# First attention of a two-layer gated cross-attention kernel: where the softmax is divided, and which engine makes the high parts

## The diff under test

The probabilities stay undivided. One reciprocal over the eight sums of a set replaces four of two sums each. TensorE multiplies the reciprocals, broadcast to 32 columns, with the identity, which spreads them over the layout of the set's result in the other half of its bank; ScalarE copies them out, and VectorE multiplies the result by them where it copied it before. The inverse of a single item's sums and GpSimd's multiplication stay only in the second attention. ScalarE evicts a projection of queries or keys once; GpSimd makes the signed high part from it and then adds. The lag of the transposes falls from 11 steps to 5, the output product moves from step 46 to 42, and the projections to other steps.

```diff
     bias0 = sb("bias0", [P, 2, QUADS])
     stack_sign = sb("stack_sign", [P, 2])
-    scale0 = sb("scale0", [P, 2])
-    high_bias0 = sb("high_bias0", [P, 2, QUADS])
     bv0, bo0 = sb("bv0", [P, D]), sb("bo0", [P, D])
...
     full0 = [acc[:, :, :].rearrange("p t d -> p (t d)"), ctx_values[:, :]]
     high0 = ctx_split[:, 0, :, :]
+    spread_den = sb("spread_den", [P, 2, SEQ])
     nmax = sb("nmax", [P, ITEMS, 2])
     den, rden = sb("den", [P, ITEMS, 2]), sb("rden", [P, ITEMS, 2])
...
             eng.wait_ge(att.s.turned_act, FIRST + it * total + n_act)
-    units0 = [("q", 0, 27), ("k", 0, 29), ("q", 1, 32), ("k", 1, 35), ("q", 2, 39), ("k", 2, 41),
-              ("q", 3, 43), ("k", 3, 45), ("v", 0, 47)]
+    units0 = [("q", 0, 27), ("k", 0, 29), ("q", 1, 32), ("k", 1, 34), ("q", 2, 37), ("k", 2, 39), ("v", 0, 41),
+              ("q", 3, 44), ("k", 3, 47)]
     att0 = Attention(
         sems["attn0"], per_bank=QUAD, chunks=QUADS, cols=[(0, SEQ), (SEQ, SEQ)],
         p=p0, pt=pt0, ctx=ctx0, wo=wo0, bo=bo0, gate=gate[:, 0:1],
         units=units0,
-        act_parts={"q": 2, "k": 2, "v": 0}, dve_parts={"q": 0, "k": 0, "v": 1},
+        act_parts={"q": 1, "k": 1, "v": 0}, dve_parts={"q": 0, "k": 0, "v": 1},
         turned_by_act=(5, 7, 9, 11, 13, 15, 19, 23, 27, 31),
-        pbuf=PBUF0, invert=6, lag=11, wo_step=46)
+        pbuf=PBUF0, invert=QUAD + 1, lag=5, wo_step=42)
     att1 = Attention(
         sems["attn1"], per_bank=2, chunks=PAIRS, cols=[(0, P), (P, SEQ)],
         p=p1, pt=pt1, ctx=ctx1, wo=wo1, bo=bo1, gate=gate[:, 1:2],
...
             def step_of(it, step, items, ahead):
                 n = step - att.invert
-                if 0 <= n < items:
+                if att is att1 and 0 <= n < items:
                     pool.wait_ge(s.inverted, FIRST + it * ITEMS + n + 1)
                     buf, slot = n % att.pbuf, n % ITEMS
-                    parts = [(0, 2, SEQ)] if att is att0 else [(0, 1, P), (1, 1, SEQ)]
-                    for qt, tiles, wd in parts:
-                        lo = att.cols[qt][0]
-                        pn = att.p[:, buf, lo:lo + tiles * wd].rearrange("p (q k) -> p q k", q=tiles)
-                        inv = rden[:, slot, qt:qt + tiles].unsqueeze(2).to_broadcast([P, tiles, wd])
+                    for qt, (lo, wd) in enumerate(att.cols):
+                        pn = att.p[:, buf, lo:lo + wd]
+                        inv = rden[:, slot, qt:qt + 1].to_broadcast([P, wd])
                         ins = pool.tensor_tensor(pn, pn, inv, ALU.mult)
                     ins.then_inc(s.normed, 1)
                 if step == LN_STATS:
...
                     if ahead is not None:
                         pool.wait_ge(s.scores, FIRST + it * ITEMS + (u.block + 1) * att.block_items)
-                    pool.tensor_tensor((qs0 if u.what == "q" else ks0)[:, u.block, :], full0[u.qk_after % 2],
+                    is_k = int(u.what == "k")
+                    pool.tensor_tensor(high0[:, u.qk_after % 2, :], full0[u.qk_after % 2],
+                                       stack_sign[:, is_k:is_k + 1].to_broadcast([P, GROUP]), ALU.mult)\
+                        .then_inc(s.signed, 1)
+                    pool.wait_ge(s.signed, FIRST + group * att.n_qk + u.qk_after)
+                    pool.tensor_tensor((ks0 if is_k else qs0)[:, u.block, :], full0[u.qk_after % 2],
                                        high0[:, u.qk_after % 2, :].bitcast(F32), ALU.add).then_inc(s.stacked, 1)
             if att is att1:
                 split_keys_context(0)
                 split_values_context(0)
+            else:
+                pool.wait_ge(first_in, 16 * 7)
             stack(0, -1, None)
             rotated(pool, att, nxt, step_of)
...
                 out = bank[TURN_BANK + n % 2]
                 if not (isinstance(it, int) and it == 0 and n < 2):
                     wait_turned_out(pe, att, it, n - 2)
-                pe.wait_ge(s.normed, FIRST + it * ITEMS + n + 1)
+                if att is att0:
+                    pe.wait_ge(s.exped, FIRST + it * 2 * ITEMS + 2 * (n + 1))
+                else:
+                    pe.wait_ge(s.normed, FIRST + it * ITEMS + n + 1)
                 col = 0
                 for kt in range(2):
                     for qt in range(2):
...
                             col += P
                 ins.then_inc(s.turned, 1)
+            def spread(it, c):
+
+                pe.wait_ge(s.inverted, FIRST + it * att.sets + c + 1)
+                slot = c * QUAD % ITEMS
+                for qt in range(2):
+                    for i in range(QUAD):
+                        pe.matmul(bank[PV_BANK][32 * i:32 * i + 32, SEQ + qt * P:SEQ + (qt + 1) * P],
+                                  rden[:, slot + i, qt:qt + 1].to_broadcast([P, 32]), ident[:, :], start=True, stop=True)
+
             def values(it, c):
                 first = c * att.per_bank
                 b, h = att.place(first)
...
                 pe.wait_ge(s.ctx_out, FIRST + it * att.sets + c)
                 unit_ready(att.unit_of("v", h // att.per_bank // 2 * 2 + b if att is att1 else 0), group)
                 if att is att0:
+                    spread(it, c)
                     for kt in range(2):
                         for i in range(QUAD):
                             n = first + i
...
                     act.wait_ge(s.stacked, FIRST + group * att.n_qk + max(0, u.qk_after - 2))
                     act.activation(full0[u.qk_after % 2], src[:, :], ACT.Identity, bias=bias0[:, is_k, u.block:u.block + 1],
                                    scale=1.0 if is_k else float(HD0) ** -0.5).then_inc(s.proj_act, 1)
-                    act.activation(high0[:, u.qk_after % 2, :], src[:, :], ACT.Identity,
-                                   bias=high_bias0[:, is_k, u.block:u.block + 1],
-                                   scale=scale0[:, is_k:is_k + 1]).then_inc(s.proj_act, 1)
                 elif u.what == "q":
                     if used is not None:
                         act.wait_ge(s.scores, FIRST + used[0])
...
             def step_of(it, step, items, ahead):
                 if 0 <= step - att.lag < items:
                     turned_out(it, step - att.lag)
+                c = set_at(att, step - 1)
+                if att is att0 and c is not None and c * att.per_bank < items:
+                    spread_out(it, c)
                 if step == LN_OUT:
                     ln(ahead[0], 7, ahead[1], (s.proj, (it + 1) * n_units))
...
                     split_x(nxt, 0, None)
                 elif step == LN_OUT and att is att1:
                     split_x(s, it + 1, None)
+
+            def spread_out(it, c):
+                act.wait_ge(s.pv, FIRST + it * att.sets + c + 1)
+                act.activation(spread_den[:, c % 2, :], bank[PV_BANK][:, SEQ:2 * SEQ], ACT.Copy).then_inc(s.spread_out, 1)
             def project_outs(it, step, ahead):
                 units, group = units_at(att, it, step, ahead)
...
                 slot, group = n % ITEMS, it + n // ITEMS
                 dve.wait_ge(s.exped, FIRST + it * 2 * ITEMS + 2 * (n + 1))
-                if att is att1:
-
-                    b = att.place(n)[0]
-                    dve.tensor_tensor(den[:, slot, :], den[:, slot, :], no_key_den[:, group * SEQS + b, :], ALU.add)\
-                       .then_inc(s.den_chain, 1)
-                    dve.wait_ge(s.den_chain, FIRST + it * ITEMS + n + 1)
+                b = att.place(n)[0]
+                dve.tensor_tensor(den[:, slot, :], den[:, slot, :], no_key_den[:, group * SEQS + b, :], ALU.add)\
+                   .then_inc(s.den_chain, 1)
+                dve.wait_ge(s.den_chain, FIRST + it * ITEMS + n + 1)
                 dve.reciprocal(rden[:, slot, :], den[:, slot, :]).then_inc(s.inverted, 1)
+
+            def invert_set(it, c):
+
+                slot = c * QUAD % ITEMS
+                dve.wait_ge(s.exped, FIRST + it * 2 * ITEMS + 2 * (c + 1) * QUAD)
+                dve.reciprocal(rden[:, slot:slot + QUAD, :], den[:, slot:slot + QUAD, :]).then_inc(s.inverted, 1)
             def mask_scores(it, n):
...
                 j, b = divmod(c % att.sets, SEQS)
                 out, src = att.ctx[:, j, b * SEQ:(b + 1) * SEQ], bank[PV_BANK][:, 0:SEQ]
                 if att is att0:
-                    ins = dve.tensor_copy(out, src)
+                    dve.wait_ge(s.spread_out, FIRST + it * att.sets + c + 1)
+                    ins = dve.tensor_tensor(out, src, spread_den[:, c % 2, :], ALU.mult)
                 else:
                     ins = dve.tensor_scalar(out, src, bv1[:, j:j + 1], None, ALU.add)
...
                 if step < items:
                     dve.wait_ge(s.scores, FIRST + it * ITEMS + step + 1)
-                if 0 <= step - att.invert < items:
+                if att is att0:
+                    n = step - att.lag
+                    if 0 <= n < items and n % QUAD == QUAD - 1:
+                        invert_set(it, n // QUAD)
```

(11 more changed lines are left out.)

## The computation

```python
x = x + tanh(g_xattn[0]) * L0_xattn(layernorm(x), ctx, ctx, mask)   # the change is in here
x = x + tanh(g_ffn[0])   * L0_ffn(layernorm(x))                     # 8 experts, top 2, and a shared one
x = x + tanh(g_xattn[1]) * L1_xattn(layernorm(x), ctx, ctx, lens)
x = x + tanh(g_ffn[1])   * L1_ffn(layernorm(x))                     # 16 experts, top 4, and a shared one

# L0_xattn
Q, K, V = heads(queries @ W_q + b_q), heads(keys @ W_k + b_k), heads(values @ W_v + b_v)
scores = where(mask, -1e9, einsum('bhqd,bhkd->bhqk', Q, K) / sqrt(8))
probs  = softmax(scores, axis=-1)
ctx    = einsum('bhqk,bhkd->bhqd', probs, V)
out    = ctx @ W_o + b_o
```

## Baseline

| what | value |
|---|---|
| median of three runs | 1100.71 us |
| profiled execution, its time | 1101.71 us |
| its span | 1099.9 us |
| mean granted TensorE clock | 0.957 |
| PE busy | 990.8 us (90%) |
| DVE busy | 712.7 us (65%) |
| ACT busy | 567.4 us (52%) |
| POOL busy | 384.8 us (35%) |
| L483 on POOL, both attentions | 255.9 us in 384 |
| share of the chain that ended last | PE 73%, DVE 19%, issue 4%, ACT 2%, POOL 1% |

### Its profile

The page is one execution under the profiler, slowest core; times in us unless marked ns, Lnnn a source line. Parts: engine busy times, 40 slices in busy tenths (PEclk is TensorE's granted clock), DMA queues, the critical chain, the costliest instruction groups (busy, mean ns, idle before and its releaser), DMA issues.

```text
span 1099.9 us, 21195 instructions
## 1 busy us (share of the span) xinstructions
PE 990.8 (90%) x7288; PEld 790.8 (72%) x7288; DVE 712.7 (65%) x2722; ACT 567.4 (52%) x1565; POOL 384.8 (35%) x515
## 2 busy tenths in 40 slices
PE   4788888979999999999799899899778999999997
PEld 1455555658899999997577577577567888878886
DVE  2698787885232323327986886877875866758665
ACT  4898797974434343438665575566613223232221
POOL 3778686865600000202653643643725000000000
PEclk9699797989999999999999899899989999999999
DMA  7000000001000000000000000500000000000000
GB/s 265 20 2 11 1 33 1 2 1 69 1 1 1 1 1 1 1 1 11 1 2 1 11 2 1 205 1 2 1 1 1 1 11 1 1 11 1 11 1 10
DMA packets 10041, 19.26 MB, mean 18 GB/s; under 512 B 2512, under 2 KB 7632, under 8 KB 9168
## 3 DMA queue, kind: packets, MB, share of 16 engines
q1 hardware_dynamic: 9936, 17.91, 4.6%
HBM read 16.86 MB, written 1.05 MB: 16 GB/s over the span
## 4 chain that ended last, share of the span: by engine, by line
PE 73%; DVE 19%; issue 4%; ACT 2%; POOL 1%; DMA 0%; SPq 0%; DVEq 0%; ACTq 0%
PE bank L798 11%; PE bank L594 9%; PE bank L595 8%; PE bank L596 8%; PE bank L692 7%; PE bank L706 7%; DVE p L1227 5%; PE bank L860 4%; PE bank L765 3%; PE bank L865 3%; PE bank L731 3%; PE bank L645 3%; PE bank L723 2%; DVE acc L1330 2%; DVE den L1216 1%
## 5 line engine op out<-in xcount | busy, mean ns | idle before, releaser
L483 POOL TENSOR_TENSOR p<-p,rden 128x512 f32<-128x512 f32 (+2 forms) x384 | 255.9, 689 | 212.0 <-DVE rden L1219 211.7
L959 ACT ACTIVATE p<-p,nmax 128x256 f32<-128x256 f32 (+1 forms) x512 | 241.0, 478 | 66.0 <-DVE nmax L1227 65.9
L1330 DVE SCALAR_TENSOR_TENSOR acc<-bank,combine,acc 128x128 f32<-128x128 f32 x384 | 108.2, 343 | 169.9 <-PE bank L798 119.1
L1227 DVE CUSTOM_DVE_ANT_0 p<-bank,mask 128x256 f32<-128x256 f32 (+1 forms) x512 | 174.5, 378 | 5.5 <-issue 5.5
L1042 ACT ACTIVATE silu<-bank 128x512 f32<-128x512 f32 x108 | 64.4, 598 | 182.4 <-PE bank L596 182.1
L706 PE MATMUL bank<-ident,p 128*128 128x128 f32 x896 | 149.7, 299 | 7.9 <-issue 6.0
L1009 ACT ACTIVATE hidden<-bank 128x512 f32<-128x512 f32 x144 | 84.8, 598 | 106.7 <-PE bank L596 100.3
L706 PEld LDWEIGHTS bank<-ident,p 128*128 128x128 f32 x896 | 110.3, 151 | 40.1 <-issue 22.9
L798 PEld LDWEIGHTS bank<-w,hidden 128*128 128x128 f32 x1152 | 134.0, 192 | 2.7
L798 PE MATMUL bank<-w,hidden 128*128 128x128 f32 x1152 | 134.2, 275 | 0.0
L467 POOL TENSOR_TENSOR rstd<-vareps,minus_half 128x4 f32<-128x4 f32 x16 | 16.2, 1013 | 326.4 <-DVE vareps L1087 326.4
(11 more groups left out here) (154 smaller groups left out, 1742.3 us busy)
## 6 DMA issues: line engine op xcount, KB each, us to landing
w<-in_w SPq DMA_DIRECT2D x2, 2304.0 KB, 13.2
ctxT<-in_ctxT SPq DMA_DIRECT2D x8, 256.0 KB, 3.4
wgate<-in_wgate SPq DMA_DIRECT2D x1, 1728.0 KB, 8.4
wup<-in_wup SPq DMA_DIRECT2D x1, 1728.0 KB, 12.0
wdown<-in_wdown SPq DMA_DIRECT2D x1, 1728.0 KB, 15.2
wqkv<-in_wqkv SPq DMA_DIRECT2D x1, 1536.0 KB, 6.5
out<-resid SPq DMA_DIRECT2D x4, 256.0 KB, 2.3
resid<-in_x SPq DMA_DIRECT2D x1, 768.0 KB, 6.2
```

Of the source, the lines that this page charges most:

```text
L483: ins = pool.tensor_tensor(pn, pn, inv, ALU.mult)
L959: act.activation(pn, pn, ACT.Exp, bias=nmax[:, n % ITEMS, qt:qt + 1], scale=-1.0, accum_out=den[:, n % ITEMS, qt:qt + 1]).then_inc(s.exped, 1)
L1227: ins = dve.tensor_tensor_reduce(att.p[:, n % att.pbuf, lo:lo + wd], src[:, lo:lo + wd], mask, -1.0, -2 * NEG, ALU.add, ALU.min, accum_out ...
L1330: ins = dve.scalar_tensor_tensor(out=acc[:, t, :], in0=bank[b][:, t * D:(t + 1) * D], scalar=combine[:, t, out - 1:out], in1=acc[:, t, :], ...
```

## Measured

Run time went up by 1.8%.

| kernel | median | spread of the runs | ratio to before, 95% interval |
|---|---|---|---|
| before | 1100.12 us (4 runs) | 1098.65 to 1103.41 | |
| changed | 1118.67 us (4 runs) | 1116.95 to 1128.97 | 1.0184 [1.0117, 1.025] |

The changed kernel is slower by 18.6 us by the medians; the ratio is that of the means, in which the longest run, 1128.97 us, weighs more. 1089 us, range 1070 to 1104, was predicted. The profiled execution has a span of 1115.7 us at a mean granted clock of 0.968.

A forecast was written before the change was run, and what follows sets the result against it. No single engine was taken to bound the first attention: ScalarE, VectorE and TensorE at low clock each fill some stretches. The terms -12 -3 -4 +3 +2 +2 = -12 gave 1089 us, range 1070 to 1104.

The forecast's parts named there:

- That VectorE would wait every fourth step, for 2 us in all: First attention: VectorE waits every fourth step for ScalarE's spread copy, can't run six steps ahead of the exponentials; 2 us lost.
- The slower outcome named in advance: ScalarE waits for TensorE, VectorE for ScalarE, half a microsecond each in 32 sets; near 1108 us; slower by over 0.5%: 0.16.
- ScalarE: 25 us of evictions go, 13 us of copies come, 12 us gained on the path: First attention: 32 high-part evictions removed, 32 spread copies at 0.4 us added; net 12 us gained, nearly all on the path.
- VectorE: 15 us of reciprocals go, 3 us gained: First attention: 128 reciprocals go, 32 come, 15 us less; VectorE bounds only part of its stretches, so 3 us gained.
- GpSimd would lose 3 us at the start: Start of the first attention: each unit passes through two GpSimd operations, 1.0 plus 1.3 us, where ScalarE paced it; 3 us lost.
- TensorE's 256 small matmuls: 9 us, 2 of them exposed: First attention: 256 added matmuls at half of 73 ns give 9 us; low clock stretches expose perhaps 2 us.
- The shorter lag: 4 us, from the last group alone: Lag from exponentials to transposes falls from 11 steps to 5; last group has six fewer items to turn; 4 us gained.
- The clock: First attention: in a third kind of stretch the granted clock falls to 0.51 and TensorE has 11.07 of 12 us.

## Looking back

### Why the prediction was wrong

The main cause of the 18.6 us is one wait. Once in every set of four items VectorE has to scale the result by a copy that ScalarE makes, and ScalarE makes it behind its exponentials and behind a copy of transposed probabilities that itself waits for TensorE. Until then VectorE doesn't start the next mask, and TensorE doesn't get to the next scores. With VectorE multiplying by a constant tile in the same place, without this wait, and with ScalarE's copy still made at its place, the kernel took 1092.2 us instead of 1118.7; with VectorE's multiplication put two steps later in its program, where ScalarE was done in 30 of the 32 sets, it took 1092.8 us. Both are faster than the 1100.1 us of before (0.9928 and 0.9934). The wait costs 26 us.

That the change without the wait comes near the 1089 us of the forecast is in good part luck. With the late multiplication, but with the transposes 11 steps behind the scores and the projections and the output product at the steps of before, the kernel took 1132.6 us. So all the rest of the change, the division after the product and the high parts on GpSimd, for which a gain of 10 us was forecast, costs 32.5 us in the old places, and the new places give 39.9 us back, where 4 were forecast. Two large errors nearly cancel. Where the 32.5 us come from is open: the mean clock of the attention is 0.89 in that run and in the kernel before alike. Its trace shows TensorE late, with VectorE waiting 57.7 us for scores between 25 and 235 us (24.7 before) and ScalarE 27.7 us for transposes (15.4 before).

Point by point:

- **That VectorE would wait every fourth step, for 2 us in all.** This is the step that failed: the mechanism was named and its size was wrong by more than ten times. The trace of the changed kernel shows 29 waits, 25.6 us in the whole attention, 0.88 us each, and the kernel takes 26 us less without them. So the kernel lost about as much as VectorE waited, with what the clock adds (last point) in it. The program of this kernel fits that: it has two banks of scores, and TensorE waits for VectorE's masks before it refills them. TensorE's wait for masks between 25 and 235 us is 33.6 us (21.7 before, first rows below), and ScalarE's exponentials wait 19.0 us for VectorE there (10.2 before). Without the wait for ScalarE the two are 21.3 and 12.8 us.
- **The slower outcome named in advance** was that ScalarE waits for TensorE and VectorE for ScalarE in every set, with 0.5 us lost in 32 sets on each of two engines, to 1108 us, at a chance of 0.16 for any slower outcome. It happened, and larger. Its own terms don't give 1108: 0.5 us in 32 sets is 16 us an engine, which added to 1089 makes 1105 us for one engine and 1121 for both, and 1118.7 was measured.
- **ScalarE: 25 us of evictions go, 13 us of copies come, 12 us gained on the path.** The sizes hold: 25.0 us went and 32 copies of 0.376 us came. The gain was to be on the path because ScalarE was full in those stretches. From 74 to 86 us it is now busy for 10.66 us of 12 where it had been for 11.99, and without the wait for 10.91: it no longer fills the stretch, with the wait or without. What the 12 us were worth by themselves no run shows. Made by ScalarE again, the high parts cost 18.1 us more than by GpSimd (1136.8 against 1118.7 us), so, with the wait in the kernel, this part of the change is worth more than was said of it.
- **VectorE: 15 us of reciprocals go, 3 us gained.** The size holds: 128 reciprocals of 0.160 us became 32 of 0.202 us, 13.9 us less. The multiplication costs what the plain copy did (0.425 against 0.417 us), and the layer norm's 24 scalings take 9.7 us where they took 13.1, which wasn't forecast. What this is worth on the path no run shows.
- **GpSimd would lose 3 us at the start.** Its eighth stacked projection began at 34.7 us and not at 33.3: 1.4 us of delay, the sign right; no run measures what it costs.
- **TensorE's 256 small matmuls: 9 us, 2 of them exposed.** The price was less than half of what it is. The row it was taken from counts 16 records for the 8 matmuls of a set, and the new matmuls also leave two records each (7800 matmul instructions, 7288 before): the trace has 23.9 us in 512 records. With 248 of them left out the kernel took 5.9 us less, while VectorE's wait for ScalarE grew from 25.6 to 27.8 us, so how much of the matmuls lies on the path isn't cleanly measured.
- **The shorter lag: 4 us, from the last group alone.** With the lag, the output product and the projections in their old places the changed kernel took 1147.5 us, 28.8 more. This term was right in sign and far too small, and it is not one of the last group: with the late multiplication in both, the distance from one group to the next is 65.1 us in the old places and 56.6 in the new. Why the old places are that slow with the new work is open; the three parts of the schedule were not taken apart, and the size may belong to all three together.
- **The clock.** Its fall was read as a property of certain stretches. It also depends on the waits. Before, it fell in each group, to 0.89 in the mean of the phase; in the changed kernel it is 0.92; with the same work and the multiplication two steps later 1.00, in the profiled execution of each. In the changed kernel TensorE was busy for 0.36 us of the 2 us from 60 us on, and ran at half clock (1.2 GHz) after it (last rows below), eight transposes then taking 1.97 us where they take 1.09. The wait just before that fall, 1.66 us, was for the layer norm on VectorE and not for a mask; in the next group TensorE waited 2.27 us for a mask before the clock fell. With the late multiplication the longest waits of the two kinds are 0.9 and 1.2 us. The clock doesn't explain why the changed kernel is slower than the one before, which was at half clock for longer (a stretch at half clock takes half its length off the mean, so 0.11 x 2 x 239 us = 53 us, against 0.08 x 2 x 258 us = 41 us). It can be part of the 26 us of the wait: at most half of 41 us, and how much was not separated. The Trainium skill, "TensorE: Matmul & The Clock Gate", section "HAM oscillation", says of a matmul kernel that waits for DMA between its bursts that such a wait puts TensorE back to its slow clock, and that the next burst starts there. This trace agrees, with waits for VectorE in the place of DMA: 0.50 is granted from 62 us on, after the row with 0.36 us of work.

TensorE's waits for masks between 25 and 235 us (us in all, times, longest), of the kernel before and of the changed one:

```profile
PE bank L692 <- DVE nmax L1227: 21.7, 16, 2.2
...
PE bank L698 <- DVE nmax L1254: 33.6, 27, 2.3
```

Stretches of 2 us of the changed kernel (busy microseconds of TensorE, its weight loads, VectorE, ScalarE and GpSimd, with instruction counts, then the granted clock):

```profile
58.00:60.00 2.00, 1.52 (x12) 1.18 (x12) 2.00 (x9) 1.51 (x5) 0.74 (x1) 1.00 0.00 0
60.00:62.00 2.00, 0.36 (x2) 0.39 (x3) 1.63 (x8) 1.42 (x6) 0.00 (x0) 0.57 0.00 0
62.00:64.00 2.00, 2.00 (x11) 1.44 (x10) 1.30 (x6) 1.57 (x5) 0.00 (x0) 0.50 0.00 0
```

TensorE looks full at half clock (2.00 of 2.00); here the full row beside a clock of 0.50 follows a nearly idle one.

The wait itself has to stay, as VectorE needs what ScalarE's copy holds, and both engines read the set's bank. The Trainium skill, "PSUM — Partial Sum Buffer", section "PSUM bank collisions raise a hardware error", says that ScalarE and VectorE reading one bank in the same 32 partitions at the same time is an error, also when the columns differ. No run here shows it; the run without the wait had ScalarE read another tile.

### What to carry to other kernels

When a change adds a result that one in-order engine makes and another takes in the same step, look at what the taker has behind that point. If other engines wait for that, count the wait in full for every set, the last group's too: here 29 waits came to 25.6 us in the trace and to 26 us of the kernel's time, where 2 us were forecast. Put the taking a few steps later in the taker's program wherever a buffer allows it; here two steps were worth 26 us and no work. Don't take a sum that comes out near the forecast for a sum whose terms are right: try the schedule apart from the work. And take the count of a row for what it is, records, before multiplying by instructions.

### What the runs showed of the hardware

- With the same work, the mean granted clock over the attention was 0.92 in the profiled execution with the wait for ScalarE and 1.00 in the one with VectorE's multiplication two steps later.
- A matmul of 32 stationary columns in float32 leaves two records of the trace. The records of 128 moving columns come to 46 ns each when four column groups are in turn (18.5 us in 400), those of 256 to 72 ns (28.6 us in 400, L742): half the columns take more than half the time.
- ScalarE's copy of 128x256 took 0.376 us out of a bank and 0.408 us out of an ordinary tile (32 copies in each run).
